# Cross-attention and mixture of experts on one core: sums over partitions by matmul, three raw weight buffers, gate columns with the scores, roots by eight

### What does this kernel compute?

```python
x = x + xattn(ctx, ctx, layernorm(x), Wk, Wv, bv, Wq, bq, Wo, bo)   # x 4 x 1024 x 256, ctx 4 x 154 x 256
f = layernorm(x).reshape(4096, 256)
shared = silu(f @ shared_w1.T) @ shared_w2.T                        # hidden 1024
top_k_gates, top_k_idx = top_k(f @ gate_w.T, 2)                     # 8 experts
gates = scatter(softmax(top_k_gates), top_k_idx)
h = einsum('td,ehd->teh', f, experts_w1)
selected = einsum('ted,te->td', einsum('teh,edh->ted', silu(h), experts_w2), gates)
x = x + (shared + selected).reshape(4, 1024, 256)
```

### What was edited?

The sum of the squares over the 128 partitions is taken by a one-column matmul with ones in TensorE's queue (VectorE first adds the two halves of each partition, to bfloat16) instead of a GpSimd all-reduce. Raw halves go round three buffers instead of two, the third in room of the weight table not yet filled, and a buffer's next load is issued as its half's last bank is evicted. The nine gate columns are appended to the key table, so that the score matmul makes them with one bank of scores instead of two; the transposed x has two buffers instead of four. Newton's iteration for the second norm takes eight tiles at a time instead of four. The count of the routing is one beat later and its bank is copied to SBUF once.

```diff
-    GROUP = 4
+    GROUP = 8
...
+        def raw_place(h):
+
+            return 0 if h == HALF - 1 else h % 3
...
+        def raw_half(h):
+            if raw_place(h) < 2:
+                return (stage, rout)[raw_place(h)][:, :]
+            return EARLY_ROOM if h < 14 else LATE_ROOM
...
-        CHOOSE, COUNT, PLACES, SPLIT, TILES = 2, 6, 7, 10, 13
+        CHOOSE, COUNT, PLACES, SPLIT, TILES = 2, 7, 8, 11, 14
...
-            def across(t, m):
-                pool.wait_ge(sm["raw_sq"], 4 * t + 2 * m + 2)
-                if t > 0:
-                    pool.wait_ge(sm["scale_ready"], 2 * (t - 1) + m + 1)
-                pool.partition_all_reduce(asq[:, m, :], psq[:, m, :], P, SUM)\
-                    .then_inc(sm["all_sq"], 1)
...
             def scores(i):
                 pe.wait_ge(sm["xnt_done"], i + 1)
-                if i >= 2:
-                    pe.wait_ge(sm["sc_sum"], i - 1)
+                if i == 0:
+                    pe.wait_ge(sm["gate_rows"], B)
+                if i >= 1:
+                    pe.wait_ge(sm["sg_done"], i)
                 for k in range(KD):
-                    last = pe.matmul(pSC[i % 2][:, 0:C], xnT[:, i % 4, k, :], ktn[:, i // JT, k, :],
+                    last = pe.matmul(pSC[:, 0:CW], xnT[:, i % 2, k, :], ktn[:, i // JT, k, :],
                                      start=(k == 0), stop=(k == 1))
...
-                for k in range(KD):
-                    last = pe.matmul(q[:, VW:VW + GL], xnT[:, i % 4, k, :], gT9[:, k, :],
-                                     start=(k == 0), stop=(k == 1))
...
+            def sum_squares(h):
+
+                pe.wait_ge(sm["norm_ready"], h + 1)
+                if h > 0:
+                    pe.wait_ge(sm["scale_ready"], h)
+                if h == sums_by(COUNT + 1):
+                    pe.wait_ge(sm["count_read"], 1)
+                pe.matmul(pRoute[:, 0:1], ones_b[:, :], norm_b[:, h % 2:h % 2 + 1], start=True, stop=True)\
+                    .then_inc(sm["all_sq"], 1)
+
+            def weight_banks(banks):
+                for k in banks:
+                    weight_bank(k)
+                    if k % 4 == 3 and k + 1 < 8 * NS:
+                        sum_squares(k // 4 + 1)
...
-                if g == 3 and t + 1 < NS:
-                    act.dma_start(raws[0].rearrange("p (c d) -> p c d", c=KH),
-                                  ew1[t].rearrange("(c p) d -> p c d", p=P)).then_inc(raw_in[0], 16)
-                if g == 7 and t + 1 < NS:
-                    act.dma_start(raws[1].rearrange("p (a h) -> p a h", a=KD),
-                                  ew2[t].rearrange("(a p) h -> p a h", p=P)).then_inc(raw_in[1], 16)
+                if g % 4 == 3 and raw_next(bank // 4) is not None:
+                    if raw_next(bank // 4) == 14:
+                        act.wait_ge(sm["places_ready"], 1)
+                    load_half(act, raw_next(bank // 4))
...
+            def norm(h):
+
+                dve.wait_ge(sm["raw_sq"], 2 * h + 2)
+                if h >= 2:
+                    dve.wait_ge(sm["all_sq"], h - 1)
+                dve.tensor_tensor(norm_b[:, h % 2:h % 2 + 1], psq[:, h % 2, 0:1], psq[:, h % 2, 1:2], ALU.add)\
+                    .then_inc(sm["norm_ready"], 1)
+
...
+                dve.tensor_copy(lgm[:, i, :], pSC[:, C:CW]).then_inc(sm["sg_done"], 1)
...
-                dve.tensor_scalar(lgm[:, i, :], q[:, D:D + GL], rinv[:, i % 2:i % 2 + 1], None, ALU.mult)\
-                    .then_inc(sm["x2_done"], 1)
-                dve.wait_ge(sm["x2_done"], 2 * i + 2)
-                dve.tensor_tensor(lgm[:, i, :], lgm[:, i, :], q[:, VW:VW + GL], ALU.add).then_inc(sm["lg_done"], 1)
+                dve.wait_ge(sm["sg_done"], i + 1)
+                dve.scalar_tensor_tensor(out=lgm[:, i, :], in0=q[:, D:D + GL], scalar=rinv[:, i % 2:i % 2 + 1],
+                                         in1=lgm[:, i, :], op0=ALU.mult, op1=ALU.add).then_inc(sm["lg_done"], 1)
...
             def last_norms(n):
 
-                first = (NT + 1 - 9) // GROUP
-                if n < 4:
-                    if n == 0:
-                        for q in range(11):
-                            newton(first, q)
-                elif n == 4:
-                    for q in range(11):
-                        newton(first + 1, q)
+                if 4 <= n < 8:
+                    for q in range(3 * (n - 4), min(3 * (n - 4) + 3, 11)):
+                        newton(LAST_GROUP, q)
```

More of the change, by code:

```diff
@@ L13 @@
 AX = mybir.AxisListType
-SUM = bass.bass_isa.ReduceOp.add
 P = 128
@@ L82, in xattn_moe_kernel @@
         nt_b = sb("nt_b", [P, NT], F32)
+        norm_b = sb("norm_b", [P, 2], BF16)
         rinv = sb("rinv", [P, 2], F32)
@@ L87, in xattn_moe_kernel @@
         psq = sb("psq", [P, 2, 2], F32)
-        asq = sb("asq", [P, 2, 2], F32)
-        norm2 = sb("norm2", [P, 2], F32)
         ebits = sb("ebits", [P, 2], I32)
@@ L107, in xattn_moe_kernel @@
         att = wts[:, NSL, :].bitcast(F32)
-        ktn = att[:, 0:B * KD * C].rearrange("p (b k c) -> p b k c", b=B, k=KD)
-        o = B * KD * C
+        CW = C + GL
+        ktn = att[:, 0:B * KD * CW].rearrange("p (b k c) -> p b k c", b=B, k=KD)
+        o = B * KD * CW
         vct = att[0:CH, o:o + B * 2 * VW].rearrange("p (b k d) -> p b k d", b=B, k=2)
@@ L152, in xattn_moe_kernel, with raw_uses, raw_next @@
         zrow = beside_att[:, 1024:1024 + 4 * 2 * D].rearrange("p (u d) -> p u d", u=4)
-        xnT = beside_att[:, 3072:3072 + 2048].bitcast(F32).rearrange("p (u k t) -> p u k t", u=4, k=2)
-        raws = [stage[:, :], rout[:, :]]
+        xnT = beside_att[:, 3072:3072 + 1024].bitcast(F32).rearrange("p (u k t) -> p u k t", u=2, k=2)
+        HALF = 2 * NS
+        EARLY_ROOM = wts[:, 6, SLOT // 2:SLOT].bitcast(F32)
+        LATE_ROOM = wts[:, NS - 1, 0:SLOT // 2].bitcast(F32)
+        def raw_place(h):
+            return 0 if h == HALF - 1 else h % 3
+        def raw_uses(h):
+            return sum(raw_place(q) == raw_place(h) for q in range(h + 1))
+        def raw_half(h):
+            if raw_place(h) < 2:
+                return (stage, rout)[raw_place(h)][:, :]
+            return EARLY_ROOM if h < 14 else LATE_ROOM
+        def raw_next(h):
+            later = [q for q in range(h + 1, HALF) if raw_place(q) == raw_place(h)]
+            return later[0] if later else None
         hring = work[:, 0:2048].bitcast(F16).rearrange("p (g s n) -> p g s n", g=BANKS, s=2)
@@ L204, in xattn_moe_kernel @@
         ps = [es.enter_context(nc.psum_tensor(f"bank{i}", [P, 512], F32)) for i in range(8)]
-        pXT, pPT = ps[0], ps[2]
-        pSC = [ps[1], ps[7]]
+        pXT, pSC, pPT = ps[0:3]
         pPV = ps[3:5]
@@ L211, in xattn_moe_kernel @@
         pRoute = ps[7]
-        pPre, pTot = pRoute[:, 0:256], pRoute[:, 256:512]
+        counts = wts[:, NSL, :].bitcast(F32)[:, 0:512]
+        pPre, pTot = counts[:, 0:256], counts[:, 256:512]
         names = """x0 x1 x2 x3 w_in c_in b_in const_ready ones_ready q_cent g_cent u_ready bv_bc bo_bc u_bc su_pe su_ev
-            values_ready gate_cols dchain pchain raw_in0 raw_in1 raw_sq all_sq scale_step newton scale_ready wt_ps
-            whi wlo xt_ps xnt_done sc_ps sc_sum sc_done exp_done pt_ps ptt_done pv_ps rinv_done x2_done lg_done sq_done
-            z_done z_hi z_lo rows0 rows1 rows2 rows3 gate_diff gate_exp gate_done mask_ready count_ps places_ready
+            values_ready gate_cols gate_rows dchain pchain raw_in0 raw_in1 raw_in2 raw_sq norm_ready all_sq scale_step newton scale_ready wt_ps
+            whi wlo xt_ps xnt_done sc_ps sc_sum sg_done sc_done exp_done pt_ps ptt_done pv_ps rinv_done x2_done lg_done sq_done
+            z_done z_hi z_lo rows0 rows1 rows2 rows3 gate_diff gate_exp gate_done mask_ready count_ps count_read places_ready
             empty_ready empty_st scat slot_in slot_ps tok_ready routed_ready outputs_ready offsets_ready tabs0 xt_in0 xt_in1 rows_in0
@@ L223, in xattn_moe_kernel @@
         sm = {n: sem(n) for n in names}
-        raw_in = [sm["raw_in0"], sm["raw_in1"]]
+        raw_in = [sm[f"raw_in{i}"] for i in range(3)]
         rows_st = [sm[f"rows{i}"] for i in range(4)]
@@ L251, in xattn_moe_kernel @@
         LAG = GROUP + 9
+        LAST_GROUP = NT // GROUP - 1
         TURN = BANKS * SH1 - 3
-        CHOOSE, COUNT, PLACES, SPLIT, TILES = 2, 6, 7, 10, 13
+        CHOOSE, COUNT, PLACES, SPLIT, TILES = 2, 7, 8, 11, 14
+        assert not any(k % 4 == 3 for k in beat_banks(COUNT))
         SETUP = 12
@@ L281, in evicted, with load_half, sums_by @@
             return sm["su_ev"], 1 + sum(kb[0] not in ("v", "vg") for kb in KINDS[:step])
+        def load_half(eng, h):
+            t, m = divmod(h, 2)
+            if m == 0:
+                to = raw_half(h).rearrange("p (c d) -> p c d", c=KH)
+                src = (sw1 if t == 0 else ew1[t - 1]).rearrange("(c p) d -> p c d", p=P)
+            else:
+                to = raw_half(h).rearrange("p (a h) -> p a h", a=KD)
```

(91 more changed lines are left out.)

### What does the profiler show before the change?

How to read it: one execution, slowest core, us unless ns; L and a number is a source line. 1 busy time by engine, 2 the same in 40 slices (tenths; PEclk the granted TensorE clock), 3 DMA queues, 4 the chain that set the end, 5 groups by cost and what they waited for, 6 DMA issues and landing times.

```text
span 828.0 us, 17776 instructions
## 1 busy us (share of the span) xinstructions
PE 734.7 (89%) x6175; PEld 647.8 (78%) x6175; DVE 391.8 (47%) x914; ACT 437.8 (53%) x778; POOL 278.4 (34%) x338
## 2 busy tenths in 40 slices
PE   4989867984689979787999999999999999989976
PEld 3878757873478768676888888888888888877865
DVE  3456756765286354444333333333333333323497
ACT  2166645663276576654555555555555555555532
POOL 1000143353517555431444443444443333321100
PEclk9797988697889999989999999999999999999999
DMA  9302233220427767402222222223332222221396
GB/s 282 107 6 87 75 97 89 84 81 29 122 66 109 82 79 114 65 16 64 65 78 78 78 78 78 77 75 76 76 78 77 75 75 77 78 59 40 100 330 239
DMA packets 101353, 75.31 MB, mean 91 GB/s; under 512 B 63255, under 2 KB 93976, under 8 KB 101272
## 3 DMA queue, kind: packets, MB, share of 16 engines
q1 hardware_dynamic: 81816, 38.49, 19.7%
q10 hardware_dynamic: 10496, 16.78, 8.8%
q0 software_dynamic: 8960, 18.92, 7.6%
HBM read 42.62 MB, written 17.90 MB: 73 GB/s over the span
## 4 chain that ended last, share of the span: by engine, by line
PE 58%; issue 15%; DVE 9%; DMA 8%; POOL 6%; ACT 3%; POOLq 0%; SPq 0%; ACTq 0%; DVEq 0%
PE bank L744 25%; PE bank L728 25%; DMA stage<-in_L_ffn_experts_w_dram 3%; DMA rout<-in_L_ffn_experts_w_dram 3%; DVE xres L1380 3%; POOL wts L460 2%; POOL slot_rows L478 1%; PE bank L675 1%; POOL wts L465 1%; ACT wts L838 1%; PE bank L657 1%; PE bank L696 1%; DVE wts L1109 1%; ACT wts L925 1%; DVE work L1416 1%
## 5 line engine op out<-in xcount | busy, mean ns | idle before, releaser
L744 PE MATMUL bank<-wts,work 128*128 (+1 forms) x2496 | 316.0, 278 | 44.6 <-DVE xres L1392 26.0
L728 PE MATMUL bank<-work,wts 128*128 128x256 f16 (+1 forms) x2688 | 320.4, 269 | 11.2 <-DMA work<-stage 5.0
L744 PEld LDWEIGHTS bank<-wts,work 128*128 128x128 f16 x2496 | 245.5, 99 | 82.1 <-issue 30.5
L728 PEld LDWEIGHTS bank<-work,wts 128*128 (+1 forms) x2688 | 254.7, 99 | 45.5 <-issue 9.5
L984 ACT ACTIVATE work<-bank,tab 128x512 f32<-128x512 f32 (+1 forms) x224 | 145.1, 655 | 223.4 <-PE bank L728 219.8
L1416 DVE SCALAR_TENSOR_TENSOR work<-work,tab 128x512 f16<-128x512 f32 x192 | 143.7, 749 | 208.6 <-ACT work L989 208.0
L513 POOL DMA_INDIRECT expert_rows<-stage,yrow x72 | 78.8, 1094 | 234.5 <-DVE stage L1406 184.1
L989 ACT ACTIVATE work<-work,tab 128x512 f16<-128x512 f32 (+1 forms) x224 | 153.1, 690 | 6.8
L506 POOL DMA_INDIRECT stage<-ln_rows,tok x72 | 70.2, 976 | 35.5 <-issue 21.3
L925 ACT ACTIVATE wts<-bank,wscale 128x512 f16<-128x512 f32 x72 | 48.5, 679 | 57.4 <-DVE wscale L1095 37.0
L478 POOL DMA_INDIRECT slot_rows<-tokf,slot_u x64 | 65.6, 1025 | 29.6 <-issue 24.3
(11 more groups left out here) (200 smaller groups left out, 567.2 us busy)
## 6 DMA issues: line engine op xcount, KB each, us to landing
stage<-in_L_ffn_experts_w_dram ACTq DMA_DIRECT2D x8, 1024.0 KB, 6.0
rout<-in_L_ffn_experts_w_dram ACTq DMA_DIRECT2D x8, 1024.0 KB
xres<-in_x_dram SPq DMA_DIRECT2D x4, 1024.0 KB, 11.0
ln_rows<-wts SPq DMA_DIRECT2D x32, 128.0 KB, 1.7
rout<-expert_rows SPq DMA_DIRECT2D x16, 256.0 KB, 4.7
stage<-expert_rows SPq DMA_DIRECT2D x16, 256.0 KB, 5.6
out_dram<-xres SPq DMA_DIRECT2D x16, 256.0 KB, 5.0
stage<-ln_rows,tok POOLq DMA_INDIRECT x72, 2.8
```

The lines of the kernel that those rows point to most:

```text
L728: last = pe.matmul(pH[g][:, r * R + at:r * R + at + w], w1_part(part, sw, k, c * P, P), xT[tau % 2][:, sx, k, at:at + w], start=first, sto ...
L744: last = pe.matmul(pY[:, h * D:(h + 1) * D], hring[:, g, sh, r * R + h * P:r * R + (h + 1) * P], w2_part(off[h] if isinstance(off, tuple) ...
```

### How long did it take before?

| | |
|---|---|
| time, median of 3 (lowest, highest) | 825.37 us (823.55, 827.49) |
| the profiled execution: time, span | 830.09 us, 828.0 us |
| busy: TensorE, VectorE, ScalarE, GpSimd | 734.7, 391.8, 437.8, 278.4 us |
| VectorE L1086 waiting for GpSimd L447, 40 to 400 us | 59.0 us in 15 waits |
| L447, partition all-reduce, x18 | 7.2 us, 401 ns each |
| one tile's gate matmuls L677 on TensorE (x4), from 62.49 us | 0.51 us |
| one weight bank's transposes L696 (x4), from 60.93 us and from 75.03 us | 0.60 us and 0.85 us |
| one chain of 12 matmuls, L728 or L744, in the middle of the run | 1.31 us |

### Did it help?

New time over old: 0.9238, so faster.

| | before | after |
|---|---|---|
| median of 4 executions | 824.47 us (823.55 to 827.49) | 762.8 us (761.07 to 765.31) |
| ratio, 95% interval | | 0.9238 (0.92 to 0.9275) |
| profiled execution: time, span | 830.09, 828.0 us | 761.07, 759.3 us |
| mean granted clock of TensorE | 0.944 | 0.979 |

The kernel is 61.7 us shorter.

The account below looks back on a forecast made before the run. Before the routed tiles TensorE was taken to be held up by GpSimd's gaps around all-reduces, not short of work. 825 us less 36 us (shared stretch) and 15 us (attention) gave 774 us, range 754 to 797 us.

Parts of the forecast that it names:

- The main cause: Before the routed tiles, GpSimd idles about 7 us each side of an all-reduce; VectorE, attention steps, weight banks and second norms queue.
- The attention stretch: Attention steps, about 118 us before the shared tiles, were to get 15 us shorter.
- about 14 us of gate matmuls: In the attention steps, four matmuls (0.51 us) a step go, about 14 us of TensorE's work.
- the warning: In the attention steps, ScalarE and VectorE have nearly as much work a step, so only 15 us were counted.
- The shared stretch: From first shared to first routed matmul, 211 us were to become 175 us, 36 us less.
- 48 beats and 48 weight banks: Shared stretch work: 48 beats of 2.62 us, 126 us, and 48 banks of 0.60 to 0.85 us, 29 to 41 us.
- The 15 us left for read-back, gather and loads: In the shared stretch, 15 us were allowed beyond the work for slot read-back, gather and loads.
- the scatter of the slots began earlier: With the gaps out of GpSimd's queue, second norms and slot scatters were to start earlier; no separate size.
- The third raw buffer: Lets a load of a raw half run ahead, where 12.90 us of one were waited for in the chain.
- the forecast's losing case: Sum in TensorE's queue stalls it about 3 us, 18 times; one score bank and scatters eat the rest: about 832 us, chance 0.03.
- Roots eight at a time: In the second norms, roots by eight halve the Newton instructions; no time of their own was given.
- Behind the first routed matmul: In the routed stretch, nothing was to change.

### Why was the prediction right, and what was mis-sized?

The forecast was 774 us, from 754 to 797 us; measured were 762.8 us. The direction and the place were right; the sizes of the terms were not.

**The main cause.** Forecast was that GpSimd idles about 7 us on each side of an all-reduce and that VectorE, the attention steps and the weight banks queue up behind. That is the main cause of the 61.7 us. In the kernel before, six of the 18 all-reduces followed elementwise work, with 38.2 us idle in all ahead of them, and six times elementwise work followed an all-reduce, with 43.2 us idle ahead of it. VectorE waited 59.0 us for sums that took 0.4 us each. With the all-reduce alone replaced by an elementwise operation at the same place in the queue, the old kernel took 776.8 us, 0.9379 of its time, and 0.0621 of 824.5 us is some 51 of the 61.7 us. With the all-reduces put back into the new kernel (roots by four) it took 818.0 us, against 766.2 us without.

The trace also shows what opens the gaps. GpSimd's queue holds instructions that the program does not write, in the kernel before at the lines of the all-reduce (L447) and of the first elementwise operation (L460):

```profile
L447 POOLq MODIFY_POOL_CONFIG  x14: 9/12/26, 13.4 to 218.5; - x14
...
L460 POOLq MODIFY_POOL_CONFIG  x12: 82/83/83, 82.0 to 195.6; - x12
```

They come in pairs: one pair at 13.4 us, long ahead of the first all-reduce, and one at the head of each of the twelve gaps. Each lasts under 0.1 us; the idle time follows it. With the elementwise operation in the all-reduce's place, and in the kernel after, these lines have none, and with the all-reduces put back there are 26 again. The Trainium skill (GPSIMD Engine Reference, 2.1 Instruction dispatch) says that the first call to a freshly loaded GpSimd kernel costs about 6 us more, for a load that no instruction of the profile shows. The trace agrees in size ahead of the all-reduce, 5.85 to 7.01 us, and shows it at each change of kind, not once; that the return to elementwise work costs 6.97 to 7.63 us stands in the trace alone. That code is loaded in these gaps no record of the trace shows.

**The attention stretch was mis-sized: 15 us forecast, 31.2 us measured (118.0 to 86.8 us).** The reasoning was that about 14 us of gate matmuls go, that some gaps go too, but that ScalarE and VectorE have nearly as much work a step. It was the other way round. The gaps alone gave 25.6 us here (92.4 us with the elementwise operation in the old kernel). Half of that is idle time of TensorE, which fell from 18.5 to 5.7 us without the gaps; the other half is its clock. Stopped by the gaps, TensorE was granted 0.84 of its clock, a mean over its two levels of 1.2 and 2.4 GHz, instead of 1.00, and 591 matmul records took 99.5 us where 590 took 86.7 us without them. The 15 us held no term for the clock. The gate matmuls were 10.6 us of TensorE's work and not 14 us: put back into the new kernel they made the stretch 4.9 us longer in one profiled execution, and the whole kernel by no more than the spread (765.1 against 762.8 us). That fits the warning that the other engines have as much to do.

**The shared stretch: 36 us forecast, 30.2 us measured (211.3 to 181.1 us).** The work, 48 beats and 48 weight banks, was sized well: TensorE was busy 155.0 us, forecast were 155 to 167 us. The 15 us left for read-back, gather and loads were too few: TensorE was idle 26 us. As forecast, the scatter of the slots began earlier, 63.5 us after the first shared matmul instead of 79.1 us. But it took until 298.3 us, so that TensorE stood 10.06 us for the slots, and its next two chains of 12 matmuls took 2.56 us each, at the lower clock level (granted 0.50), instead of 1.31 us.

**The third raw buffer** was credited with letting loads run ahead, without a price of its own. It had one: without it the new kernel took 0.9431 of the old time instead of 0.9238, some 16 us more (an estimate; the two intervals allow 5 to 27 us). In the chain of waits through the shared stretch stand six loads of raw halves then, 76.5 us together, and none with three buffers. With two, TensorE waited 29.4 us in eight waits for the squares and their addition in that stretch; with three, 5.0 us in two waits. That is the forecast's losing case (the sum stalls TensorE) in small. Beside all-reduces on GpSimd, three buffers and the new gate columns gave 818.0 us, so the buffer does little while the gaps hold the kernel up. Whether it needs the sum in TensorE's queue to pay is not shown: no run puts a third buffer beside the elementwise operation on GpSimd, and with two buffers four loads, 50.8 us, stand in the chain there too.

**Roots eight at a time** were counted as halving instructions. They changed nothing that can be measured (766.2 us with four, 762.8 us with eight, overlapping intervals): with four, GpSimd was ready earlier and waited 26.01 instead of 12.80 us for the places that VectorE works out.

**Behind the first routed matmul** nothing was expected to change, and the 448.5 us measured against 450.8 us are near that. The 5 us at the setup are not explained by the change; profiled executions of variants that leave the setup alone differ as much (42.7 to 48.7 us).

Two errors of opposite sign, 16 us too little in the attention and 6 us too much in the shared stretch, leave 10 of the 11 us by which the forecast was too high. That the total came out so near is in part luck.

### What carries over to other kernels?

An operation of 0.4 us can keep its engine idle for 13 to 14 us on its two sides: look at the idle time ahead of the operation and ahead of the next one on that engine, above all where its releaser is "issue", before trusting its duration, and look for instructions at its line that the program did not write. Replace it once by a plain operation at the same place; that separates its own price from that of its place in the queue. When a sum moves into the queue of the engine that sets the pace, look at what that engine then waits for: here it was the loaded and squared half, 29.4 us with two buffers and 5.0 us with three.

### What was not expected of the hardware?

The gap depends on what GpSimd ran last. In the kernel before, an all-reduce behind elementwise operations waits 6 to 7 us, and elementwise work behind an all-reduce about 7 us, but between slot scatters there is no such gap, and no MODIFY_POOL_CONFIG stands behind 218.5 us:

```profile
251.98 0.96 POOL L478 DMA_INDIRECT slot_rows<-tokf,slot_u  x1 [0.30 <-issue]
252.97 0.36 POOL L447 PARTITION_ALL_REDUCE asq<-psq  x1
253.49 1.02 POOL L478 DMA_INDIRECT slot_rows<-tokf,slot_u  x1 [0.16 <-issue]
```

In the kernel after, the row of scatters has two holes, of 10.80 and 7.11 us, with no releaser shown. From 220 to 250 us, around the first, the DMA engines were busy 0.94 of the time with 126 GB/s, where raw halves, rows and scatters met. But the holes go by the count of scatters: they stand ahead of the 29th and the 57th of the 64, 28 apart, and ahead of the 57th in all seven profiled kernels, with 5.98 to 9.35 us. That speaks against a chance meeting of transfers. What causes them was not tried and stays open.
